# Two self attentions: the output projection moved into the loop over tiles, and in one of them heads picked by zeroed output weights

### Which function is being tuned?

```python
# layer 0: windows of 4 rows, stride 2 ("local", la); every row lies in one or two windows
qkv = xw @ w_qkv                                   # xw = x[:, idx], (B, W, 4, 256)
dots = einsum('bwqhd,bwkhd->bwhqk', q, k) * 256 ** -0.5
o = einsum('bwhqk,bwkhd->bwqhd', softmax(dots), v).reshape(B, W, 4, 256)
out = zeros_like(x).at[:, idx.reshape(-1)].add((o @ w_out + b_out).reshape(B, W * 4, 256))

# layer 1: rotated queries and keys, causal ("ra")
q, k, v = rotate(x) @ Wq.T, rotate(x) @ Wk.T, x @ Wv.T
attn = softmax(where(causal, q @ k.T, -inf) / sqrt(hd))
out = (attn @ v, heads side by side) @ Wo.T + bo
x = x + out
```

### What was edited?

The loop over tiles is written out (no hardware loop on ScalarE and VectorE). Inside it TensorE projects tile t-1 (local) or t-2 (causal) between the transposes of tile t and its product by V, into PSUM bank 3, and VectorE adds the result of the tile before that to x ahead of its probabilities. What is left for after the loop are the projections of the last one or two tiles and the last two or three adds, with the norm. In the local attention ScalarE copies the product out as it is, in two copies; GpSimd makes four copies of `wo`, each with the rows of all but one head of every group set to zero, and the projection sums over 4 heads x 2 halves: eight matmuls for a tile where there were two. VectorE's sum of four masked copies is gone there, and stays in the causal one.

```diff
+        by_head = W == 2
+        if by_head:
+            wo_of = sb("wo_of", [P, HG, C, D])
...
+        BS, BP, BO, BA = 0, 2, 3, 4
+        LAG, HEADS_OUT = (1, 2) if by_head else (2, HG)
...
             def _(pool):
+                if by_head:
+                    pool.wait_ge(weights_loaded, 16 * 5)
+                    for h in range(HG):
+                        nc.gpsimd.tensor_scalar(wo_of[:, h, :, :], wo[:, :, :], k.const("head_in_group")[:, h:h + 1], None,
+                                                ALU.mult).then_inc(wo_ready, 1)
                 residual.gpsimd(pool)
...
+                def project(t):
+                    if t >= 1:
+                        pe.wait_ge(residual.x_ready, t)
+                    if by_head:
+                        pe.wait_ge(heads_ready, HEADS_OUT * (t + 1))
+                        pe.wait_ge(wo_ready, HG)
+                        parts = [(heads[:, t % 2, h, c, :, :].rearrange("p b q -> p (b q)"), wo_of[:, h, c, :])
+                                 for h in range(HG) for c in range(C)]
+                    else:
+                        pe.wait_ge(attn_ready, t + 1)
+                        parts = [(attnT[:, c, t * P:(t + 1) * P], wo[:, c, :]) for c in range(C)]
+                    for n, (columns, w) in enumerate(parts):
+                        last = nc.tensor.matmul(ps[:, BO, 0:D], columns, w, start=n == 0, stop=n == len(parts) - 1)
+                    last.then_inc(proj_done, 1)
...
                     last.then_inc(pt_done, 1)
+                    if t >= LAG:
+                        project(t - LAG)
                     pe.wait_ge(pt_ready, t + 1)
...
-                pe.wait_ge(attn_ready, NT)
-                for t in range(NT):
-                    for c in range(C):
-                        last = nc.tensor.matmul(ps[:, t, 0:D], attnT[:, c, t * P:(t + 1) * P], wo[:, c, :],
-                                                start=c == 0, stop=c == C - 1)
-                    last.then_inc(proj_done, 1)
+                for t in range(NT - LAG, NT):
+                    project(t)
                 residual.tensor(pe)
...
+                def heads_out(t, par):
+
+                    act.wait_ge(av_done, t + 1)
+                    if t >= 2:
+                        act.wait_ge(proj_done, t - 1)
+                    for c in range(C):
+                        nc.scalar.copy(heads[:, par, :, c, :, :],
+                                       ps[:, BA:BA + TB, c * P:(c + 1) * P].rearrange("p b (h q) -> p h b q", h=HG)
+                                       ).then_inc(heads_ready, 1)
...
-                    own_heads(t, par)
...
+                    (heads_out if by_head else own_heads)(t, par)
...
+                def add(t):
+                    dve.wait_ge(proj_done, t + 1)
+                    return nc.vector.tensor_tensor(k.x[:, t, :], ps[:, BO, 0:D], k.x[:, t, :], ALU.add)
+
                 def step(t, par):
-                    if seen(t, 2):
+                    if t >= 2 and not by_head:
                         attention_out(t - 2, par)
+                    if t >= LAG + 1:
+                        add(t - LAG - 1).then_inc(residual.x_ready, 1)
                     probabilities(t)
...
-                residual.vector(dve, add_projection(nc, k, dve, proj_done))
+                for t in range(NT):
+                    step(t, t % 2)
+                if not by_head:
+                    attention_out(NT - 2, 0)
+                    attention_out(NT - 1, 1)
+                residual.vector(dve, add, NT - LAG - 1)
```

More of the change, by code:

```diff
@@ L316, in normalise, with vector @@
                                      self.k.rstd[:, t:t + 1], ALU.subtract, ALU.mult).then_inc(self.zT.src_ready, 1)
-    def vector(self, dve, add):
+    def vector(self, dve, add, added=0):
         for n in range(NT + 4):
             for lag, step in ((1, self.stats), (2, self.mean), (4, self.normalise)):
-                if lag == 1 and n < NT:
+                if lag == 1 and added <= n < NT:
                     add(n).then_inc(self.x_ready, 1)
@@ L786, in self_attention @@
             sem(n) for n in ("probs_ready", "pt_done", "pt_ready", "av_done", "heads_ready", "attn_ready", "proj_done"))
[L787 to L802, removed]
+        order_sem, wo_ready = sem("vector_order"), sem("wo_ready")
+        BS, BP, BO, BA = 0, 2, 3, 4
+        LAG, HEADS_OUT = (1, 2) if by_head else (2, HG)
         with nc.Block() as block:
@@ L866, in step @@
                     last.then_inc(pt_done, 1)
+                    if t >= LAG:
+                        project(t - LAG)
                     pe.wait_ge(pt_ready, t + 1)
                     if t >= 1:
-                        pe.wait_ge(heads_ready, HG * t)
+                        pe.wait_ge(heads_ready, HEADS_OUT * t)
                     for c in range(C):
@@ L911, in block_queries @@
                 def block_queries(t, par):
-                    if seen(t, 2):
+                    if t >= 2:
                         act.wait_ge(scores_done, t - 1)
-                        own_wait(act, k)
                     for h in range(HG):
@@ L917, in block_queries @@
                             Qblk[:, par, :, :, h, :],
-                            QT[:, :, bass.ds(t * P, P)].rearrange("p c (b q) -> p c b q", b=TB),
+                            QT[:, :, t * P:(t + 1) * P].rearrange("p c (b q) -> p c b q", b=TB),
                             ACT.Copy, scale=k.const("head_in_group")[:, h:h + 1]).then_inc(qblk_ready, 1)
@@ L940, in step @@
                 def step(t, par):
-                    if exists(t + 2, NT):
+                    if t + 2 < NT:
                         block_queries(t + 2, par)
                     act.wait_ge(pt_done, t + 1)
-                    if seen(t, 1):
+                    if t >= 1:
                         act.wait_ge(av_done, t)
                     nc.scalar.copy(PT[:, :, :].rearrange("p g r -> p (g r)"), ps[:, BP, :]).then_inc(pt_ready, 1)
-                    if exists(t + 1, NT):
+                    if t + 1 < NT:
                         exponentials(t + 1)
-                    own_heads(t, par)
-                own_wait(act, k)
+                    (heads_out if by_head else own_heads)(t, par)
                 act.wait_ge(proj_in_ready, 8)
@@ L954, in _ @@
                 exponentials(0)
-                each_tile(act, step)
+                for t in range(NT):
+                    step(t, t % 2)
                 residual.scalar(act)
@@ L1022, in attention_out @@
                     dve.wait_ge(heads_ready, HG * t + HG)
-                    own_wait(dve, k)
-                    nc.vector.tensor_reduce(attnT[:, :, bass.ds(t * P, P)],
+                    nc.vector.tensor_reduce(attnT[:, :, t * P:(t + 1) * P],
                                             heads[:, par].rearrange("p h c b q -> p c (b q) h"), AX.X, ALU.add
                                             ).then_inc(attn_ready, 1)
+                def add(t):
+                    dve.wait_ge(proj_done, t + 1)
+                    return nc.vector.tensor_tensor(k.x[:, t, :], ps[:, BO, 0:D], k.x[:, t, :], ALU.add)
                 def step(t, par):
-                    if seen(t, 2):
+                    if t >= 2 and not by_head:
                         attention_out(t - 2, par)
+                    if t >= LAG + 1:
+                        add(t - LAG - 1).then_inc(residual.x_ready, 1)
                     probabilities(t)
-                    if exists(t + 1, NT):
+                    if t + 1 < NT:
                         centre(t + 1, 1 - par)
                 centre(0, 0)
-                each_tile(dve, step, order, 3 if W == 1 else 5)
-                attention_out(NT - 2, 0)
-                attention_out(NT - 1, 1)
-                residual.vector(dve, add_projection(nc, k, dve, proj_done))
+                for t in range(NT):
+                    step(t, t % 2)
+                if not by_head:
+                    attention_out(NT - 2, 0)
+                    attention_out(NT - 1, 1)
+                residual.vector(dve, add, NT - LAG - 1)
 def local_attention(nc, k):
```

### What did one profiled run look like?

One profiled execution on the slowest core, in us unless ns is written; L12 is line 12 of the kernel. 1 busy time (PEld: TensorE's weight loads), 2 busy tenths in 40 slices (PEclk: granted clock), 3 DMA queues, 4 the chain that ended last, 5 costly groups with the idle time before them and its releaser, 6 DMA issues. The chain is left out here.

```text
span 1422.3 us, 26423 instructions
## 1 busy us (share of the span) xinstructions
PE 1187.3 (83%) x7944; PEld 911.2 (64%) x7945; DVE 662.8 (47%) x1868; ACT 566.0 (40%) x1629; POOL 287.3 (20%) x457
## 2 busy tenths in 40 slices
PE   6999999967647899991499999988886499999993
PEld 3777777745535799980244444444575499989893
DVE  3555555553975200017155554555486333433343
ACT  2555555514531444430334343432362044444441
POOL 3112112110002222224111111121001123333331
PEclk9999999978557899995699999999856599999997
DMA  6221111116003566641913030300000558676774
GB/s 210 56 54 44 46 54 44 33 36 202 1 0 97 175 202 199 201 130 63 314 42 119 0 118 0 118 1 1 1 2 3 175 155 234 234 239 238 257 245 129
DMA packets 105076, 159.11 MB, mean 112 GB/s; under 512 B 20376, under 2 KB 81722, under 8 KB 105024
## 3 DMA queue, kind: packets, MB, share of 16 engines
q1 hardware_dynamic: 100608, 146.39, 32.5%
q0 software_dynamic: 4416, 12.06, 2.5%
HBM read 149.20 MB, written 9.18 MB: 111 GB/s over the span
## 5 line engine op out<-in xcount | busy, mean ns | idle before, releaser
L1860 PEld LDWEIGHTS ps<-e_xT,e_win 128*128 128x128 f32 x2208 | 256.3, 195 | 19.0 <-issue 17.6
L1860 PE MATMUL ps<-e_xT,e_win 128*128 128x128 f32 x2208 | 260.0, 278 | 10.0 <-DMA e_bin<-in_L_ffn_bg_dram 6.3
L1871 PE MATMUL ps<-w_second,e_hT 128*128 x736 | 166.5, 379 | 0.0
L1871 PEld LDWEIGHTS ps<-w_second,e_hT 128*128 128x128 f32 x736 | 136.3, 190 | 16.6
L2045 DVE SCALAR_TENSOR_TENSOR e_hT<-e_tanh,e_gelu 128x128 f32<-128x128 f32 x184 | 57.7, 314 | 161.7 <-ACT e_tanh L1904 159.8
L1901 ACT ACTIVATE e_gelu<-ps,e_bin 128x128 f32<-128x128 f32 x184 | 67.5, 367 | 137.9 <-PE ps L1860 129.5
L1907 ACT ACTIVATE e_hT<-ps,e_bin 128x128 f32<-128x128 f32 x184 | 67.5, 367 | 90.8 <-PE ps L1860 78.3
L639 ACT ACTIVATE ca_probs<-ca_masked,ca_nbias 128x257 f32<-128x257 f32 x128 | 63.5, 498 | 70.6 <-DVE ca_nbias L714 70.6
L2069 DVE TENSOR_TENSOR e_y<-ps,e_bout 128x256 f32<-128x256 f32 x23 | 9.8, 425 | 150.0 <-PE ps L1871 150.0
L1745 POOL DMA_INDIRECT y_rows<-e_y,e_scatter_at x46 | 48.7, 1059 | 129.5 <-DVE e_y L2069 120.9
L710 DVE CUSTOM_DVE_ANT_0 ca_masked<-ps,ca_hide 128x257 f32<-128x257 f32 x128 | 49.4, 423 | 41.7 <-PE ps L545 41.7
(11 more groups left out here) (285 smaller groups left out, 2194.5 us busy)
## 6 DMA issues: line engine op xcount, KB each, us to landing
e_win<-in_L_ffn_W_dram SPq DMA_DIRECT2D x23, 1024.0 KB
e_win<-in_L_ffn_Wi_dram SPq DMA_DIRECT2D x23, 1024.0 KB, 8.7
e_win<-in_L_ffn_Wg_dram SPq DMA_DIRECT2D x23, 1024.0 KB, 9.5
ca_ctxT<-in_ctxT_dram SPq DMA_DIRECT2D x32, 257.0 KB, 2.8
sa_ctxT<-in_ctxT_dram SPq DMA_DIRECT2D x16, 514.0 KB, 4.0
w_second<-in_L_ffn_W_dram SPq DMA_DIRECT2D x8, 1024.0 KB, 12.1
sa_rows<-in_ctx_dram SPq DMA_DIRECT2D x32, 256.0 KB
w_second<-in_L_ffn_Wo_dram SPq DMA_DIRECT2D x8, 1024.0 KB, 12.1
```

Source lines behind the costliest of these rows:

```text
L1860: last = nc.tensor.matmul(ps[:, HB + n % 4, i * SLOT:(i + 1) * SLOT], w[:, par, c, n * P:(n + 1) * P], xT[:, c, :], start=c == 0, stop=c = ...
L1871: last = nc.tensor.matmul(ps[:, YB, 0:D], hT[:, par, n, :], k.w_second[:, one, n, :].rearrange("p e d -> p (e d)"), start=n == 0, stop=n = ...
```

### What were the times without the change?

| what | before |
|---|---|
| median of 3 runs | 1431.66 us |
| the profiled execution's own time | 1424.18 us |
| its span in the profile | 1422.3 us |
| TensorE busy, share of span | 1187.3 us, 83% |
| VectorE busy | 662.8 us, 47% |
| ScalarE busy | 566.0 us, 40% |
| GpSimd busy | 287.3 us, 20% |
| TensorE clock granted, mean | 0.889 of full speed |

### What was expected?

VectorE was taken to set the local loop's pace and TensorE to limit the causal loop. Gains of 1 + 5.5 + 1 made about 7 us less, 1425 us, range 1416 to 1437.

### Faster or slower?

Change in run time: -0.37%.

The changed kernel takes 1424.3 us (median of 20 runs, 1418.45 to 1431.52); the kernel before takes 1430.74 us in the same comparison (20 runs, 1423.72 to 1433.81). The medians differ by 6.4 us; the ratio of the two sets of runs is 0.9963 with a 95% interval of 0.9948 to 0.9977, about 5 us less, clear of noise. The profiled execution took 1419.44 us and its span is 1417.3 us; its mean granted clock is 0.912, against 0.889 in the profiled execution before.

What follows compares the result with a forecast made beforehand.

Steps and rivals of the forecast that it cites:

- the local stage: Local attention, loop and end: six tiles about 55 us against 56.4, and about 5.5 us less behind the loop.
- the causal stage: Causal attention, loop and end: about 5 us more in the loop, about 5 us less at the end, counted 0 to -2.
- The local end: Behind the local loop: 9.07 us shrink to 3.4, the last sum of 1.9 goes, projection costs 2.5: about 5.5 us less.
- The local loop: Six tiles of the local attention's loop take about 55 us against 56.4 before, with TensorE mostly near the full clock.
- the first tile mixed, about 11, and most others near the full clock: Local loop: a tile takes about 12.3 us at the lower clock, 8.3 at the full one; six take about 55.
- The rival forecast: Local loop's clock stays low: six tiles at 12.3 us cost 17 more, kernel about 1441 us; slower by over 0.2%: 0.20.
- The causal loop: TensorE is the limit: 1.71 us of projection adds about 1 us to five tiles, 5 us, less if the clock rises.
- The causal end: Behind the causal loop: six of eight projections leave the end, worth about 5 us less.

### Why was the prediction right, and where two of its steps were not?

The forecast was 1425 us, about 7 us less, in a range of 1416 to 1437; the measured median is 1424.3 us and the ratio 0.9963 says about 5. The direction and the sum held, the sum by luck: the local stage was to gain 6.9 us and gained 1.7, and the causal stage was to gain up to 2 and gained 5.9. The main cause of the measured gain is that the ends of both attentions got shorter: from the last transposes to the next stage 22.74 to 17.63 us in the local one and 23.84 to 19.83 us in the causal one, 9.1 us in all; the causal loop gave 1.9 us more, and the local loop took 3.4 us back. With the causal attention put back alone, its loop returned to 31.53 us and its end to 23.5, while the local one stayed at 59.55 and 17.63.

- **The local end, 5.5 us less forecast: right, 5.1 measured.** One projection of 3.69 us is left where eight took 9.07, and VectorE's last sum is gone. The forecast's own terms (9.07 - 3.4 + 1.9 - 2.5) make 5.1 and not 5.5, and two of them were off by about 1 us in opposite ways: up to the end of the last product by V the changed kernel took 3.5 us more where 2.5 was forecast, and behind it 8.6 us less where 7.6 was. The gain in this stage needs both halves of the change: with the projection in the loop but the sum kept, the local end was 21.2 us, and loop and end together 79.28 us against 79.14 before.
- **The local loop, 1.4 us less forecast: wrong, 3.4 us more.** The step that failed is "the first tile mixed, about 11, and most others near the full clock". The first took 11.15 us and the tile at the full clock 8.41, forecast 8.3; but only one of six was such a tile. The other four took 10.0 to 10.1 us, with 0.83 to 0.84 granted and parts of their projections at the lower clock, 1.2 GHz (4.8 to 5.3 us instead of 3.62). The forecast had the prices right and the number of fast tiles wrong; nothing read from the kernel before, whose two loops stood at 0.50 throughout, showed that the clock would stay up from tile to tile. The rival forecast, 12.3 us for each tile at the lower clock, did not come either: the six tiles took 10.0 on average. That it was the clock, not TensorE being full, is shown by three more unread matmuls a tile in the idle stretch: the clock stayed up, five tiles took 8.41 us each, the six 53.41 instead of 59.84, and the kernel 1416.85 us.
- **The causal loop, 5 us more forecast, "less if the clock rises": wrong in sign, 1.9 us less.** The reckoning took TensorE's 1.2 GHz as given and let two more matmuls stretch every tile. Instead the granted clock went from 0.50 to 0.82, transposes, product and scores got faster with it, and VectorE took over the pace at 5.9 us a tile where TensorE had set 6.4. Four unread matmuls a tile in the loop of the kernel before did the same (0.88, 29.32 us). Two of them did it for the scores of two tiles out of four (1.98 us each, 3.6 in the other two), 32.19 us in all, although the changed kernel has just as many. Its loop took 29.6 us in all three traces that have it, with 1.98 us for the scores of every tile; why in its timing the clock is back in time for them, and in the other not, was not settled.
- **The causal end, 5 us less forecast: 4.0 measured, and 2.9 in two other runs with the same code there.** The left-out term is a wait: TensorE stood 6.2 us ahead of the projection of tile 6, for an add of tile 5 that stands behind VectorE's last sum, because all projections now go through one PSUM bank. It was read from the trace and not tested by a run of its own. The 1.1 us between 4.0 and 2.9 are the clock: the last tile's transposes and projection took 0.66 and 1.12 us in the one trace, and 1.11 and 1.91 in the others.

The errors of the two loops, +4.8 and about -7 us against the forecast, have opposite signs and one cause, the granted clock, and they nearly cancelled. The Trainium skill, page "TensorE: Matmul & The Clock Gate", section "HAM oscillation — how this bites in real kernels", describes a loop whose clock falls in the wait between tiles, so that each tile starts at the lower one. The local loop's trace agrees in part. The waits here are for VectorE, 1.77 us a tile. Behind them three tiles did start at the lower clock, with transposes of 0.93 to 1.11 us; one started at the full clock (0.66) and lost it during its projection (5.31 us instead of 3.62), and with the causal attention put back three tiles did that. So the clock fell while the engine was at work, too, and not only in the wait.

### What carries over to other kernels?

When work is moved onto TensorE inside a loop of small matmuls, reckon the tile at both clocks and ask what raises and what drops it: here the same tile of the local loop took 8.4 us or 10.1, and three unread matmuls a tile, put where TensorE stood idle, were worth 6.4 us. Work taken out of the end of a stage pays fully only if what is left there waits for nothing new: look at the buffers that the loop reuses and at what stands ahead of their release in the other engine's order. Where a sum of two terms comes out right, check each stretch by itself, since two errors can hide each other.

### What did the runs show of the hardware?

TensorE at work is not TensorE at its full clock: in the causal loop of the kernel before with two unread matmuls a tile, the engine shows 14.79 us busy in a stretch of 14.79 us, and the granted clock is 0.50 throughout. That is two tiles; in each about half of the 7.4 us goes to scores, 32 records of 32 columns with a weight load for each, which take 3.6 us at the lower clock and 1.98 at the full one. Four unread matmuls of 256 columns a tile, in the same place, brought 0.88 over five tiles and 1.00 in three of them. The Trainium skill, page "TensorE: Matmul & The Clock Gate", section "What's actually happening", says that the throttled state is the default and that activity releases it. In this trace the profile's busy time does not tell when: both stretches show the engine busy, 14.79 of 14.79 us at 0.50 and 26.14 of 29.32 at 0.88, and only the granted clock tells them apart.
